# Two key tiles' sums move from GpSimd to VectorE, and a merge moves forward on GpSimd's queue

## The chip, the core and the metric

One core of a Trainium2 chip. The metric is the device time of one execution in microseconds, median of several runs. Five engines matter here: TensorE (PE, with its weight loads as PEld), VectorE (DVE), ScalarE (ACT), GpSimd (POOL) and SyncE (SP), which only issues DMAs. GpSimd issues DMAs too, among them ones that add to what lies at the target. The engines run their own instruction lists in order and meet through semaphores.

## What is computed

Cross attention with grouped heads, a residual and a layer norm, all in 32-bit floats. x is 4 x 1024 rows of 1024, the context 4 x 1601 rows of 1024. There are 32 query heads of 32 columns and 8 key/value heads; 4 query heads share one.

```
q = x @ Wq + bq;  k = ctx @ Wk + bk;  v = ctx @ Wv + bv
scores = einsum('bkgld,bksd->bkgls', q, k) / sqrt(32) + mask
attn = softmax(scores, axis=-1)
out = einsum('bkgls,bksd->bkgld', attn, v)
y = out @ Wo + bo + x
return (y - mean(y)) * rsqrt(var(y) + 1e-6) * gamma + beta
```

## The kernel before

Three stages follow one another: `project` (q, k and v, split in high and low parts, to DRAM), `attend`, and `output` (normalisation by the softmax sums, the projection by Wo, residual and layer norm). The change lies in `attend` (from line 418).

`attend` makes NSTEP = 64 steps. A step is one block of LQ = 512 queries of one batch and one key/value head with its G = 4 query heads; it runs over the ST = 13 tiles of 128 keys (the last has 65). Four steps are a quad; a loop runs over the quads, with the first and the last written out beside it, so its 14 rounds have 13 back edges.

TensorE's work in a step is written out by hand in the string ORDER (line 429). Each letter is one piece:

- L: logits of one tile and one head, transposed (keys on partitions, 512 queries), one matmul of line 789 into one of three banks. ScalarE takes the exponential of each (line 933) into `weights`.
- S: one half of the scores of 128 queries and one head (line 744, two matmuls), for the step that follows: they are needed only for the row maxima. VectorE reduces each half to its maximum (line 880). There are two score buffers, one for each half, so that score k waits for the maximum of score k-2 (line 739). There are 32 in a step, k = 0 to 31, and VectorE takes them in the same order; row m lies 6 rows (LEAD) ahead. Behind the sixteenth row the two halves are joined (line 884, `row_max`).
- M: one tile of weights times v (line 799, four heads, `mixed`).
- P: the denominators of the step before, by ones times `sum_pool` (line 799, `logit<-sum_pool,ones`).
- T: the maxima turned, for the next step's shift (line 775); ScalarE and VectorE make its two parts (lines 939 and 888).

The softmax's sum over keys takes two ways. The tiles REST = (2, 5, 8, 11) are added by DMA: GpSimd issues three accumulating transfers of 1 MB a step, of tiles 5, 8 and 11 onto the buffer of tile 2 (`add_rest`, line 671). The other nine, POOL = (0, 1, 3, 4, 6, 7, 9, 10, 12), are added by GpSimd itself into `sum_pool`, which has two buffers, one for even steps and one for odd: eight additions of 128 x 2048 (line 660), the first of tiles 0 and 1, each later one of a further tile onto the sum. A last accumulating transfer, `merge` (line 678), adds the buffer of tile 2 to `sum_pool`; it waits for the eighth addition and for the third transfer (lines 675 and 676). P waits for it. On GpSimd's queue the merge of a step stands behind the first addition of the step that follows (lines 685 to 687).

The POOL tiles have a ring of four weight buffers, the REST tiles 5, 8 and 11 a ring of two, tile 2 two of its own. Ahead of the first exponential of a tile ScalarE waits until the tile that lay in its buffer has been mixed and added (lines 925 to 930): tile 6 takes the buffer of tile 0 of the same step, tile 4 that of tile 12 of the step before, tile 11 that of tile 5.

VectorE's list of a step is the 32 maxima, with `row_max` and one `copy_lo` among them (lines 891 to 898).

Of the kernel before, what the change touches and what calls it, by code (L numbers as in the profile page):

```python
# [22 lines left out]
ALU = mybir.AluOpType  # L23
# [394 lines left out]
def attend(nc, mask_flat, q_dram, k_dram, v_dram, a_dram, d_dram, ident, mask_size, wo, wo_early):  # L418
# [5 lines left out]
    POOL = tuple(st for st in range(ST) if st not in REST)  # L424
    RINGS = (4, 2)
    BASES = 2
    NPOOL = len(POOL) - 1

    ORDER = "LLLSLSLLSLMSLLSLMMSLLSLLSLSLLSLMMSLLSLLSLSLLSLMMSLLSLLSLSLLSLPMMLSLSLLLSLSTMMLLSLLSLSLLSLSLLSLMMSLS"
    FIRST_MIX = 1  # L430
# [45 lines left out]
    with ExitStack() as held:  # L476
# [13 lines left out]
        half_max = [sb(f"half_max{i}", [P, G, NLT, 2]) for i in range(2)]  # L490
        row_max = [sb(f"row_max{i}", [P, G, NLT]) for i in range(2)]
        parts_t = sb("parts_t", [NROW, 2, P], F32R)
        weights = [sb(f"weights{i}", [P, G, LQ]) for i in range(BASES + sum(RINGS))]
        sum_pool = [sb(f"sum_pool{i}", [P, G, LQ]) for i in range(2)]
        ones = sb("ones", [P, HD])
        mixed_sb = [sb(f"mixed_sb{i}", [P, LQ]) for i in range(2)]
# [25 lines left out]
        shift_in = [sem(f"shift_in{i}") for i in range(QB)]  # L522
        logit_done = sem("logit_done")
        exp_done = sem("exp_done")
        pool_added = sem("pool_added")
        pool_seen = sem("pool_seen")
        rest_added = sem("rest_added")
# [113 lines left out]
        @block.gpsimd  # L641
        def _(pool):

            nc.gpsimd.memset(ones[:], 1.0).then_inc(const_done, 1)
            for i, k in enumerate(k_sb):
                pool.wait_ge(const_done, 1 + i)
                nc.gpsimd.memset(k[STACK:SHIFT, :].bitcast(F32), 1.0).then_inc(const_done, 1)

            def add(quad, s, n):

                step, st = quad * QUAD + s, POOL[n + 1]
                w = min(P, S - st * P)
                pool.wait_ge(exp_done, quad * (QUAD * ST * G) + (s * ST + st + 1) * G)
                if n == 0:
                    pool.wait_ge(denom_done, step + 1)
                    first = weights[buffer(s, POOL[0])]
                else:
                    pool.wait_ge(pool_added, step * NPOOL + n)
                    first = sum_pool[s % 2]
                nc.gpsimd.tensor_tensor(sum_pool[s % 2][0:w], first[0:w], weights[buffer(s, st)][0:w], ALU.add).then_inc(pool_added, 1)  # L660

            def add_rest(quad, s, k):

                step, st = quad * QUAD + s, REST[k]
                pool.wait_ge(exp_done, quad * (QUAD * ST * G) + (s * ST + st + 1) * G)
                if k == 1:
                    pool.wait_ge(mix_done, quad * (QUAD * ST) + (s * ST + REST[0] + 1 + MIX0))
                else:
                    pool.wait_ge(rest_added, step * (16 * (len(REST) - 1)) + 16 * (k - 1))
                pool.sem_inc(pool_seen, 1)  # L670
                pool.dma_start(weights[buffer(s, REST[0])][:], weights[buffer(s, st)][:], accum_op=ALU.add).then_inc(rest_added, 16)  # L671

            def merge(step, s):

                pool.wait_ge(pool_added, step * NPOOL + NPOOL)
                pool.wait_ge(rest_added, step * (16 * (len(REST) - 1)) + 16 * (len(REST) - 1))
                pool.sem_inc(pool_seen, 1)
                pool.dma_start(sum_pool[s % 2][:], weights[buffer(s % QUAD, REST[0])][:], accum_op=ALU.add).then_inc(rest_merged, 16)

            def sums(quad, s, first=False):  # L680
                for n in range(NPOOL):
                    for k, st in enumerate(REST):
                        if k and POOL[n] < st < POOL[n + 1]:
                            add_rest(quad, s, k)
                    add(quad, s, n)
                    if n == 0 and not first:
                        merge(quad * QUAD + (s - 1), s - 1)

            pool.wait_ge(flag_done, 1)
            any_mask = pool.value_load(flag[0:1, 0:1], min_val=0, max_val=1)  # L690

            def clamp_max(a, lts):
                for lt in lts:
                    pool.wait_ge(mask_in[lt], a * 16 + 16)

                    pool.sem_inc(mask_max_seen, 1)
                    nc.gpsimd.tensor_scalar(mask_max[:, lt, :], mask_max[:, lt, :], -FAR, None, ALU.max).then_inc(mask_ready[lt], KVH // QUAD)

            def clamp_exp(a):
                pool.wait_ge(mask_exp_in, a * (16 * NLT) + 16 * NLT)  # L700

                pool.sem_inc(mask_exp_seen, 1)

                nc.gpsimd.tensor_scalar(mask_exp[:], mask_exp[:], -FAR, None, ALU.max).then_inc(mask_exp_ready, KVH // QUAD)

            def queries(a, first=False, final=False):
                with pool.If(any_mask > 0):
                    clamp_exp(a)
                for n in range(KVH):
                    if n >= KVH - 2 and not final:  # L710
                        with pool.If(any_mask > 0):
                            clamp_max(a + 1, range(0, 2) if n == KVH - 2 else range(2, NLT))
                    sums(a * (KVH // QUAD) + n // QUAD, n % QUAD, first and n == 0)

            with pool.If(any_mask > 0):
                clamp_max(0, range(NLT))
            queries(0, first=True)
            with pool.Fori(1, NLQ - 1) as a:
                queries(a)
            queries(NLQ - 1, final=True)  # L720
            merge(NSTEP - 1, QUAD - 1)
# [144 lines left out]
        @block.vector  # L866
        def _(dve):
            dve.sem_inc(max_done, MAX0)
            nc.vector.tensor_reduce(count, mask_size[:], mybir.AxisListType.X, ALU.max).then_inc(count_done, 1)
            dve.wait_ge(count_done, 1)  # L870
            nc.vector.tensor_scalar(count, count, 0.0, None, ALU.not_equal).then_inc(count_done, 1)
            dve.wait_ge(total_done, 1)
            nc.vector.tensor_scalar(flag[:], mixed[0:1, 0:1], 0.0, None, ALU.not_equal).then_inc(flag_done, 1)
            dve.wait_ge(const_done, 1 + QB)

            def maxima(quad, m, j):
                k = m % NROW
                n = quad * (2 * QUAD * NROW) + 2 * m
                dve.wait_ge(score_done, n + (j + 1))
                nc.vector.tensor_reduce(half_max[m // NROW % 2][:, k % G, k // G, j:j + 1], score[j][:, :, 0:HALVES[j][2]], mybir.AxisListType.XY, ALU.max).then_inc(max_done, 1)  # L880
                if k == NROW - 1 and j:
                    step, par = quad * QUAD + m // NROW, m // NROW % 2
                    dve.wait_ge(max_done, n + (2 + MAX0))
                    nc.vector.tensor_reduce(row_max[par][:], half_max[par][:], mybir.AxisListType.X, ALU.max).then_inc(row_done, 1)

            def copy_lo(step):
                dve.wait_ge(hi_copied, step + 1)
                nc.vector.scalar_tensor_tensor(out=parts_t[:, 1, :], in0=logit[TURN % BANKS][0:NROW, 0:P], scalar=-1.0, in1=parts_t[:, 0, :].bitcast(F32),
                                               op0=ALU.mult, op1=ALU.subtract).then_inc(lo_copied, 1)

            def quad_steps(quad, first=False, last=False):
                for s in range(QUAD):
                    for k in range(2 * NROW):
                        m = NROW * (s + 1) + LEAD + k // 2
                        if k == LO_AT and not (last and s == QUAD - 1):
                            copy_lo(quad * QUAD + (s + 1))
                        if not (last and m >= QUAD * NROW):
                            maxima(quad, m, k % 2)

            for m in range(NROW + LEAD):  # L900
                for j in range(2):
                    maxima(0, m, j)
                if m == NROW + 3:
                    copy_lo(0)
            quad_steps(0, first=True)
            with dve.Fori(1, NQUAD - 1) as quad:
                quad_steps(quad)
            quad_steps(NQUAD - 1, last=True)

        @block.scalar  # L910
        def _(act):
# [4 lines left out]
            def exponents(quad, s, u):  # L916
# [3 lines left out]
                if h == 0 and not (isinstance(quad, int) and quad == 0 and before < 0):  # L920

                    if st == REST[0]:
                        act.wait_ge(rest_merged, quad * (16 * QUAD) + (16 * before + 16))
                    else:
                        act.wait_ge(mix_done, quad * (QUAD * ST) + (before * ST + old + 1 + MIX0))

                        if old in POOL:
                            act.wait_ge(pool_added, quad * (QUAD * NPOOL) + (before * NPOOL + max(POOL.index(old), 1)))
                        else:
                            act.wait_ge(rest_added, quad * (QUAD * 16 * (len(REST) - 1)) + 16 * (before * (len(REST) - 1) + REST.index(old)))  # L930
                act.wait_ge(logit_done, quad * (QUAD * ST * G) + ((s * ST + st) * G + h + 1 + LOGITS0))
# [313 lines left out]
```

## Time and profile before

| | |
|---|---|
| runs of the kernel | 3967.89 us median (3964.56 to 3978.52) |
| the profiled execution | 3971.06 us, span 3969.4 us, mean granted clock 0.963 |
| attention stage | about 807 to 3559 us of the span |
| busy: PE, PEld | 3806.3 us (96%), 2407.2 us (61%) |
| busy: DVE, ACT, POOL | 2502.5 us (63%), 2037.3 us (51%), 2905.9 us (73%) |
| maxima, line 880 | 2048, 1895.0 us busy |
| additions, line 660 | 512, 2124.8 and 304.3 us busy |

Matmuls are pipelined and their ends are modelled, so a busy PE is not a PE at its peak. A row of a timeline has the start, the time, engine and line, the operation with its tiles and forms and how many were joined; a bracket holds the idle time of the engine before it and what ended it. Waits are by engine and line: who waited for whom, the sum in us, how often, and the longest.

### The profile page before, as it was taken

To read this page: it belongs to the slowest core of one execution; us is meant where nothing else is said; L and a number is where in the kernel's file an instruction comes from. 1 tells how busy PE (TensorE), PEld (TensorE's weight loads), DVE (VectorE), ACT (ScalarE), POOL (GpSimd) and SP (SyncE) were. 2 spreads that over 40 slices of the span, in tenths; PEclk is the share of its full clock that TensorE was granted. 3 is DMA by queue.
4 is the path that set the end of the run, shared out by engine and by line. 5 is a ranking of instruction groups with operands and counts; after the bars stand their busy time and mean duration, and the time that the engine had idled before them with its cause. 6 is when DMAs were issued, how large, how long until landed. Compare 5 with 4: busy or idle time off the path is not lost. (4 is left out here: it accounts for less than half of the span.)

```text
span 3969.4 us, 66216 instructions
## 1 busy us (share of the span) xinstructions
PE 3806.3 (96%) x20274; PEld 2407.2 (61%) x20274; DVE 2502.5 (63%) x2890; ACT 2037.3 (51%) x3854; POOL 2905.9 (73%) x1108
## 2 busy tenths in 40 slices
PE   8999999799999999999999999999999999967998
PEld 7998888555555555555555555555555555525887
DVE  3334444477767676676777767677676767715666
ACT  2222111056666666666666666666666666641110
POOL 1111111169989899999999999999999999973664
PEclk9999999789999999999999999999999999977999
DMA  5445555547667666766766766666766766655664
GB/s 176 143 139 184 205 200 183 140 94 154 147 132 153 139 141 135 154 137 136 153 144 143 154 135 145 148 145 140 154 137 143 153 135 145 127 139 177 191 196 132
DMA packets 286020, 598.38 MB, mean 151 GB/s; under 512 B 126848, under 2 KB 164096, under 8 KB 252928
## 3 DMA queue, kind: packets, MB, share of 16 engines
q0 software_dynamic: 58368, 339.25, 38.2%
q1 hardware_dynamic: 223056, 245.09, 23.1%
q10 hardware_dynamic: 4272, 9.96, 0.7%
q8 instruction: 175, 2.87, 0.3%
q14 instruction: 149, 1.22, 0.1%
HBM read 236.11 MB, written 88.60 MB: 82 GB/s over the span
## 5 line engine op out<-in xcount | busy, mean ns | idle before, releaser
L880 DVE TENSOR_REDUCE half_max<-score 128x1 f32<-128x800 f32 (+1 forms) x2048 | 1895.0, 986 | 799.5 <-PE score L744 797.3
L933 ACT ACTIVATE weights<-logit 128x512 f32<-128x512 f32 (+1 forms) x3328 | 1736.2, 603 | 855.6 <-PE logit L789 831.4
L660 POOL TENSOR_TENSOR sum_pool<-sum_pool,weights 128x2048 f32<-128x2048 f32 (+1 forms) x448 | 2124.8, 4743 | 40.8 <-ACT weights L933 21.4
L789 PE MATMUL logit<-q_sb,k_sb 98*128 98x512 f32 (+1 forms) x3328 | 1207.4, 420 | 39.8 <-issue 37.2
L744 PE MATMUL score<-k_sb,q_sb 96*128 96x400 f32 (+1 forms) x4096 | 1225.8, 382 | 15.4 <-DMA k_sb<-k_parts 10.6
L744 PEld LDWEIGHTS score<-k_sb,q_sb 96*128 96x128 f32 x4096 | 703.0, 195 | 581.3 <-DVE half_max L880 399.2
L799 PE MATMUL mixed<-weights,v_sb 128*32 128x512 f32 x6656 | 825.0, 610 | 0.7 <-ACT weights L933 0.7
L789 PEld LDWEIGHTS logit<-q_sb,k_sb 98*128 98x128 f32 (+1 forms) x3328 | 618.1, 189 | 280.7 <-issue 151.3
L799 PEld LDWEIGHTS mixed<-weights,v_sb 128*32 128x32 f32 x6656 | 178.8, 110 | 402.2 <-ACT weights L933 223.2
L660 POOL TENSOR_TENSOR sum_pool<-weights 128x2048 f32<-128x2048 f32 x64 | 304.3, 4754 | 114.2 <-ACT weights L933 110.3
L405 POOL DMA_DIRECT2D q_parts<-o_hi x64 | 34.5, 540 | 299.1 <-DMA q_parts<-o_lo 141.6
L1103 PE MATMUL acc<-wo_hi,a_hi 128*128 128x512 f32 x512 | 202.5, 395 | 44.6 <-DVE a_lo L1158 37.7
L308 ACT ACTIVATE o_hi<-summed,bq_scaled 128x512 fp32r<-128x512 f32 x64 | 44.1, 689 | 312.6 <-PE summed L228 312.6
L1103 PE MATMUL acc<-wo_hi,a_lo 128*128 128x512 f32 x512 | 201.6, 394 | 0.0
L1103 PE MATMUL acc<-wo_lo,a_hi 128*128 128x512 f32 x512 | 201.4, 393 | 0.0
L362 DVE TENSOR_SCALAR full<-summed,bq_scaled 128x512 f32<-128x512 f32 x64 | 48.1, 751 | 197.8 <-ACT o_hi L308 197.8
L1212 POOL TENSOR_TENSOR total<-total,beta_row 128x1024 f32<-128x1024 f32 x32 | 102.2, 3193 | 95.5 <-DVE total L1179 95.5
L288 ACT CAST t_hi<-turned 128x512 fp32r<-128x512 f32 x168 | 95.3, 584 | 141.1 <-PE turned L223 140.9
L671 POOL DMA_DIRECT2D weights<-weights x192 | 166.6, 868 | 0.0
L1205 POOL TENSOR_TENSOR total<-total,bo_row 128x1024 f32<-128x1024 f32 x32 | 90.6, 2834 | 80.4 <-DMA total<-in_x 80.1
L411 POOL DMA_DIRECT2D v_rows<-v_out x52 | 28.1, 540 | 162.6 <-DMA v_rows<-v_out 103.8
L333 DVE TENSOR_TENSOR t_lo<-turned,t_hi 128x512 fp32r<-128x512 f32 x168 | 113.0, 685 | 41.8 <-ACT t_hi L288 41.6
(80 smaller groups left out, 2654.4 us busy)
## 6 DMA issues: line engine op xcount, KB each, us to landing
weights<-weights POOLq DMA_DIRECT2D x192, 1024.0 KB, 7.5
sum_pool<-weights POOLq DMA_DIRECT2D x64, 1024.0 KB, 7.3
q_sb<-q_parts SPq DMA_DIRECT2D x192, 256.0 KB, 3.9
k_sb<-k_parts SPq DMA_DIRECT2D x192, 200.1 KB, 6.3
rows<-in_ctx SPq DMA_DIRECT2D x26, 1024.0 KB, 5.2
landing<-in_mask_Bx1xSxS_ff SPq DMA_DIRECT2D x32, 800.5 KB, 5.2
rows<-in_x SPq DMA_DIRECT2D x16, 1024.0 KB, 5.3
q_parts<-o_hi POOLq DMA_DIRECT2D x64, 256.0 KB, 2.3
```

The lines of the kernel that those rows point to most:

```text
L288: nc.scalar.copy(t_hi[par][:, t, :], turned[t % 2][:]).then_inc(hi_done, 1)
L333: nc.vector.tensor_tensor(t_lo[par][:, t, :], turned[t % 2][:], t_hi[par][:, t, :].bitcast(F32), ALU.subtract).then_inc(lo_done, 1)
L660: nc.gpsimd.tensor_tensor(sum_pool[s % 2][0:w], first[0:w], weights[buffer(s, st)][0:w], ALU.add).then_inc(pool_added, 1)
L671: pool.dma_start(weights[buffer(s, REST[0])][:], weights[buffer(s, st)][:], accum_op=ALU.add).then_inc(rest_added, 16)
L744: last = nc.tensor.matmul(score[j][:, c, 0:w], q_sb[buf][0:STACK, h, lt * P:(lt + 1) * P], k_sb[buf][0:STACK, start:start + w], start=True ...
L789: last = nc.tensor.matmul(bank[0:w, :], k_sb[s][:, keys], q_sb[s][:, h, :], start=True, stop=not masked, skip_group_check=masked)
L799: last = nc.tensor.matmul(out[h * HD:(h + 1) * HD, :], lhs, rhs[0:w, h, :], start=start, stop=stop)
L880: nc.vector.tensor_reduce(half_max[m // NROW % 2][:, k % G, k // G, j:j + 1], score[j][:, :, 0:HALVES[j][2]], mybir.AxisListType.XY, ALU.m ...
L933: nc.scalar.activation(weights[buffer(s, st)][0:w, h, :], logit[u % BANKS][0:w, :], ACT.Exp).then_inc(exp_done, 1)
L1103: last = nc.tensor.matmul(acc[j * NT + t][:, n, :], a[:, k, cols], w[:, k, out_cols], start=(k == 0 and m == 0), stop=(k == KVH - 1 and m ...
L1205: nc.gpsimd.tensor_tensor(total[r][:], total[r][:], bo_row[:], ALU.add).then_inc(resid_done, 1)
L1212: nc.gpsimd.tensor_tensor(total[r][:], total[r][:], beta_row[:], ALU.add).then_inc(final, 1)
```

## The change

The first two POOL tiles, 0 and 1, are added by VectorE into `sum_pool`, one head at a time: a reduction over the two buffers, 512 sums of two for each partition. For that the weight buffers become slices of one tensor. The four reductions stand in VectorE's list ahead of the maxima k = 6, 8, 10 and 12. GpSimd's first addition is now that of tile 3 onto `sum_pool`, and it waits for the four reductions; seven additions are left. The merge of the step before is issued ahead of all additions of a step. ScalarE's wait for tiles 0 and 1 is now for the reductions.

```diff
-    NPOOL = len(POOL) - 1
+    NPOOL = len(POOL) - 2
+    PAIR_AT = (6, 8, 10, 12)
...
-        weights = [sb(f"weights{i}", [P, G, LQ]) for i in range(BASES + sum(RINGS))]
+        all_weights = sb("weights", [P, BASES + sum(RINGS), G, LQ])
+        weights = [all_weights[:, i] for i in range(BASES + sum(RINGS))]
...
             def add(quad, s, n):
 
-                step, st = quad * QUAD + s, POOL[n + 1]
+                step, st = quad * QUAD + s, POOL[n + 2]
                 w = min(P, S - st * P)
                 pool.wait_ge(exp_done, quad * (QUAD * ST * G) + (s * ST + st + 1) * G)
                 if n == 0:
-                    pool.wait_ge(denom_done, step + 1)
-                    first = weights[buffer(s, POOL[0])]
+                    pool.wait_ge(pair_added, step * G + G)
                 else:
                     pool.wait_ge(pool_added, step * NPOOL + n)
-                    first = sum_pool[s % 2]
-                nc.gpsimd.tensor_tensor(sum_pool[s % 2][0:w], first[0:w], weights[buffer(s, st)][0:w], ALU.add).then_inc(pool_added, 1)
+                nc.gpsimd.tensor_tensor(sum_pool[s % 2][0:w], sum_pool[s % 2][0:w], weights[buffer(s, st)][0:w], ALU.add).then_inc(pool_added, 1)
...
             def sums(quad, s, first=False):
+                if not first:
+                    merge(quad * QUAD + (s - 1), s - 1)
                 for n in range(NPOOL):
                     for k, st in enumerate(REST):
-                        if k and POOL[n] < st < POOL[n + 1]:
+                        if k and POOL[n + 1] < st < POOL[n + 2]:
                             add_rest(quad, s, k)
                     add(quad, s, n)
-                    if n == 0 and not first:
-                        merge(quad * QUAD + (s - 1), s - 1)
...
+            def add_pair(quad, s, h):
+
+                step = quad * QUAD + s
+                if h == 0:
+                    dve.wait_ge(exp_done, quad * (QUAD * ST * G) + (s * ST + POOL[1] + 1) * G)
+                    dve.wait_ge(denom_done, step + 1)
+                pair = sorted(buffer(s, st) for st in POOL[:2])
+                both = all_weights[:, pair[0]:pair[1] + 1:pair[1] - pair[0], h, :]
+                nc.vector.tensor_reduce(sum_pool[s % 2][:, h, :], both.rearrange("p b l -> p l b"), mybir.AxisListType.X, ALU.add).then_inc(pair_added, 1)
...
+                        if k in PAIR_AT:
+                            add_pair(quad, s, PAIR_AT.index(k))
...
-                        if old in POOL:
-                            act.wait_ge(pool_added, quad * (QUAD * NPOOL) + (before * NPOOL + max(POOL.index(old), 1)))
+                        if old in POOL[:2]:
+                            act.wait_ge(pair_added, quad * (QUAD * G) + (before * G + G))
+                        elif old in POOL:
+                            act.wait_ge(pool_added, quad * (QUAD * NPOOL) + (before * NPOOL + POOL.index(old) - 1))
```

## Rows read from the trace of the kernel before

**Rows 1.** Waits of the attention stage, 1000 to 3400 us.
```profile
DVE half_max L880 <- PE score L744: 711.7, 424, 5.6
PEld score L744 <- DVE half_max L880: 338.5, 864, 0.8
...
POOL sum_pool L660 <- ACT weights L933: 66.3, 28, 5.4
POOL sum_pool L678 <- DMA weights<-weights: 56.4, 36, 2.7
PE logit L789 <- issue: 37.2, 13, 4.6
...
ACT weights L933 <- POOL sum_pool L660: 7.9, 3, 3.2
```
**Rows 2.** VectorE's timeline, 1130 to 1230 us; then all `row_max` with first and last start.
```profile
1132.14 0.19 DVE L884 TENSOR_REDUCE row_max<-half_max 128x16 f32<-128x32 f32 x1
...
1183.40 0.19 DVE L884 TENSOR_REDUCE row_max<-half_max 128x16 f32<-128x32 f32 x1
...
1224.57 0.19 DVE L884 TENSOR_REDUCE row_max<-half_max 128x16 f32<-128x32 f32 x1
...
L884 DVE TENSOR_REDUCE row_max<-half_max x64: 185/186/189, 807.0 to 3481.9; 128x16 f32<-128x32 f32 x64
```
**Rows 3.** VectorE's timeline in a regular step, around 2070 us.
```profile
2069.03 4.59 DVE L880 TENSOR_REDUCE half_max<-score 128x1 f32<-128x804 f32 x5 [1.60 <-PE score L744]
2075.21 4.59 DVE L880 TENSOR_REDUCE half_max<-score 128x1 f32<-128x800 f32 x5 [1.58 <-PE score L744]
```
**Rows 4.** Groups by shape, 1000 to 3400 us: busy us, mean ns of one; idle us.
```profile
L880 DVE TENSOR_REDUCE half_max<-score 128x1 f32<-128x800 f32 x900 | 885.4, 984 | 467.2 <-PE score L744 467.0
...
L884 DVE TENSOR_REDUCE row_max<-half_max 128x16 f32<-128x32 f32 x57 | 10.6, 186 | 2.0
```
**Rows 5.** TensorE's timeline in the same regular step, 2060 to 2100 us.
```profile
2060.62 0.98 PE L789 MATMUL logit<-q_sb,k_sb 98*128 98x512 f32 x3
...
2070.98 0.63 PE L744 MATMUL score<-k_sb,q_sb 96*128 96x400 f32 x2
2071.45 0.63 PE L789 MATMUL logit<-q_sb,k_sb 98*128 98x512 f32 x2
...
2077.63 0.64 PE L789 MATMUL logit<-q_sb,k_sb 98*128 98x512 f32 x2
2078.11 0.58 PE L744 MATMUL score<-k_sb,q_sb 96*128 96x400 f32 x2
...
2095.03 0.40 PE L789 MATMUL logit<-q_sb,k_sb 98*128 98x512 f32 x1
```
**Rows 6.** GpSimd's timeline in the last two steps, 3440 to 3560 us.
```profile
3469.38 9.91 POOL L660 TENSOR_TENSOR sum_pool<-sum_pool,weights 128x2048 f32<-128x2048 f32 x2
...
3499.45 0.86 POOL L671 DMA_DIRECT2D weights<-weights  x1
3500.04 4.88 POOL L660 TENSOR_TENSOR sum_pool<-sum_pool,weights 65x2048 f32<-65x2048 f32 x1
...
3509.69 9.88 POOL L660 TENSOR_TENSOR sum_pool<-sum_pool,weights 128x2048 f32<-128x2048 f32 x2
...
3547.17 0.87 POOL L678 DMA_DIRECT2D sum_pool<-weights  x1 [2.11 <-DMA weights<-weights]
```
**Rows 7.** Line 671's accumulating transfers, from issue to landing.
```profile
DMA to landing us min/median/max: 6.9/7.5/12.2
```
**Rows 8.** TensorE's timeline in the last step.
```profile
3498.04 2.43 PE L789 MATMUL logit<-q_sb,k_sb 98*128 98x512 f32 x5 [0.22 <-ACT weights L933]
...
3554.25 1.94 PE L799 MATMUL logit<-sum_pool,ones 128*32 128x512 f32 x8 [17.45 <-DMA sum_pool<-weights]
```
**Rows 9.** Line 1212's additions in the output stage: duration in ns, shortest, median, longest.
```profile
L1212 POOL TENSOR_TENSOR total<-total,beta_row x32: 2327/2390/4381, 3625.1 to 3962.3; 128x1024 f32<-128x1024 f32 x32
```

More of the change, by code:

```diff
@@ L524, in attend @@
         exp_done = sem("exp_done")
+        pair_added = sem("pair_added")
         pool_added = sem("pool_added")
```

## The prediction

> **What bounds the kernel now.** I read the waits of the attention stage first [rows 1]. VectorE and TensorE wait for each other: VectorE's score maxima wait 711.7 us for scores, TensorE's weight loads for scores wait 338.5 us for maxima (864 times). GpSimd, the engine that the change relieves, is waited for only three times, 7.9 us in all (ScalarE's exponentials), and waits itself for exponentials (66.3 us) and for its accumulating transfers (56.4 us). So it is nearly full, but it holds nobody up.
>
> Next the length of a step, from one row maximum to the next [rows 2]: 1183.40 to 1224.57 is 41.17 us, a regular step; 1132.14 to 1183.40 is 51.26 us, a step with the loop's back edge. From 807.0 to 3481.9 there are 63 steps in 2674.9 us, 82 us more than 63 regular ones; that belongs to the 13 back edges, where TensorE stands in "issue", 37.2 us in 13 waits [rows 1].
>
> Then VectorE inside one regular step [rows 3]. Between two pairs of mixes it reduces five score halves without a gap: 4.59 us for five of 0.984 us [rows 4], so one starts (4.59 - 0.984) / 4 = 0.90 us after another. It then idles 1.58 us (the bracket) while TensorE mixes. Score k must wait for maximum k-2, since there are two score buffers, and TensorE works in the order of its list. Numbered within the step, the group at 2069.03 is maxima 5 to 9, the next 10 to 14. Maximum 6 ends at 2069.03 + 0.90 + 0.984 = 2070.91 and score 8 starts at 2070.98 [rows 5]; maximum 12 ends at 2075.21 + 1.80 + 0.984 = 2077.99 and score 14 starts at 2078.11. **In these stretches VectorE sets TensorE's pace**; its idle time is in the mixes alone.
>
> GpSimd does eight additions a step in a cycle that, where nothing holds it, takes 3509.69 - 3469.38 = 40.3 us [rows 6], under the 41.17 of the step.
>
> **The change part by part.** *The price of one pair reduction.* No row shows it: 1024 elements read, 512 written, from SBUF, four times a step. Nearest are the other two reductions [rows 4]: 800 elements in 984 ns, 32 elements in 186 ns, thus 1.039 ns an element; 1024 elements give 186 + 992 x 1.039 = 1217 ns. Back to back a reduction overlaps its neighbour by 0.984 - 0.90 = 0.083, so a pair pushes what follows by 1.13 us. Below: if only the 512 outputs counted, 186 + 480 x 1.039 - 83 = 0.60 us. Above: if all 186 ns of the small one were the price of its 16 groups of two, 512 groups would take 5.95 us. I take 1.13: the 800-element row is nearest in length, and at the small row a group cannot cost much unless the fixed part is nothing. A gain I exclude, since VectorE only gets work.
>
> A rule speaks against this price. The rows show reductions of 0.984 us starting every 0.90 us [rows 3, 4]. The Trainium skill, "VectorE: DVE Perf Modes", section "The DRAIN you can't avoid", says that each operation is followed by a flush of about its duration less 266 ns in which the next doesn't start. By it a pair would hold VectorE 1.217 + 0.951 = 2.17 us and the sum below would be 4 x 2.17 - 1.68 = 7.0 us a step, 441 us (estimates from the page); the trace disagrees, as no such flush stands between the maxima.
>
> *Where the four pairs fall.* They stand ahead of maxima 6, 8, 10 and 12. Their own waits (exponentials of tile 1, denominators of two steps before) are met long before. By the views of VectorE and TensorE [rows 3, 5]:
> - Pair 0 delays maximum 6 and with it score 8: TensorE +1.13.
> - Pair 1 delays maximum 8, now 2.26 late. Score 10 comes behind the mixes and doesn't feel it.
> - Pair 2: VectorE's slot behind maximum 9, free at 2069.03 + 5 x 0.90 = 2073.53 before, is free at 2075.79, with the pair 2076.92. Maximum 10 started at 2075.21, so it is 1.71 late: of three pairs the idle time has taken 2075.21 - 2073.53 = 1.68.
> - Pair 3 goes to 2078.05 + 1.80 = 2079.85 at its slot's end (done 2079.94); maximum 12 and score 14 are 2.84 late, and nothing behind catches up, as the next mixes start that much later.
>
> So **4 x 1.13 - 1.68 = 2.84 us a step**. It holds in steps 0 to 62, 63 steps (the last has no maxima): 179 us. With 0.60 only pairs 0 and 3 show, 1.2 us a step, 76 us; with 5.95, 4 x 5.95 - 1.68 = 22 us, 1390 us. If the overlap of 0.083 fails, 4 x 1.217 - 1.58 = 3.3 us, 207 us.
>
> *GpSimd's removed addition* (4.9 us in rows 6) is worth nothing on the path: 40.3 us was under the step already, and the waits for GpSimd add up to 7.9 us. If that cover were gone, it would cost what GpSimd's cycle exceeds the step by; with seven additions the cycle shrinks instead. What it does after: its first addition waits for pair 3, at 2079.94 - 2060.62 = 19.3 us after the step's first logit [rows 5]. Seven additions and three issued transfers take 3469.38 to 3500.04 + 4.88, 35.5 us [rows 6], until 54.9, which is 10.9 in the next step of 44.0 us.
>
> *The waits that move.* ScalarE's exponential of tile 4 needs that last addition; its logit ran at about 2071.7 [rows 5], 11.1 after the start and 12.2 now: 1.3 us to spare. Tile 6 now waits for the pairs: its logit, the second at 2077.63, moves with score 13 by 1.71 to about 2079.6, ends near 80.0, and the pairs are done at 2079.94; behind that exponential stand ScalarE's later ones, but nothing is lost by these rows. Tile 11 needs the first accumulating transfer, issued behind two additions, 9.9 after pair 3 [rows 6], and landed 7.5 later (6.9 to 12.2) [rows 7], at 17.4; its logit at 2095.03 + 2.84 [rows 5] stands 17.9 behind the pair: 0.5 to spare. Costs nothing, but thinly.
>
> *The merge in front.* Issued at 10.9 it must first wait for the transfer of tile 11, issued 5.5 earlier (the row at 3499.45 against the last addition's end) and landing at 12.9. On POOL's queue only the additions stand behind it, and they wait for pair 3 until 19.3 anyway; SP's queue is not touched. It lands within 12.2 more in the worst of rows 7, before the denominators: they stand behind score 19, one group of five (6.18) behind score 14, 17.5 + 6.2 + 2.84 = 26.5 into the step. Free. **At the end** it is not free: in the last step there are no maxima, the pairs are early, and the seven additions wait for the merge. The last step's logits begin about 3497.2 (the row at 3498.04 is its third to seventh) [rows 8]. Before, the seven ran from 3509.69 [rows 6], 12.5 after that; now from 12.9 + 0.6 = 13.5. The final merge at 3547.17 [rows 6] and the denominators at 3554.25 [rows 8] move by +1 us.
>
> *Back edges.* The change moves transfers against them. Bounds: all 82 us gone, or each like the longest, 51.26 - 41.17 = 10.1 x 13 = 131, so +49. I take none.
>
> **Sum.** 179 + 1 = 180 us on the profiled execution's 3971.06 (span 3969.4), 4151; this execution is 3.2 above the median of the runs, so 4148 us.
>
> **Rivals.**
> 1. *Tile 11's transfer becomes the wait* on ScalarE: 0.5 us to spare, and landings up to 12.2 [rows 7]. One us a step gives 62 more, 4210. Against: the median landing. 0.10.
> 2. *VectorE and GpSimd block each other on SBUF.* GpSimd's additions of the output stage have a median of 2390 ns but a longest of 4381 [rows 9], beside VectorE's two-operand work. Here only pair 0 would meet an addition: it wants to start 9.3 into the step, the last addition ends at 10.9: 1.6 x 62 = 99 more, 4247. Against: a pair reduction reads one operand. 0.04. The Trainium skill, "SBUF — State Buffer", section "SBUF: two separate sides", has the pair of ports as an exclusive lock, taken by VectorE only in a two-port mode or with two SBUF inputs; by that rule this rival falls; rows 9 agree that there is a lock, and no row shows a reduction beside an addition with both in SBUF.
> 3. *A pair holds VectorE for its own duration once more* before the next reduction can start: 4 x 2.43 - 1.68 = 8.0 a step, 506 us, 4475. Against: the maxima overlap [rows 3]. 0.02. The Trainium skill, "VectorE: DVE Perf Modes", section "The DRAIN you can't avoid", has such a rule, with the 441 us above.
> 4. *The price per group is high* (1.5 us and up: over 4.3 a step, 4240 or more): 0.05; *it is low* (0.8 or less: two pairs show, 1.6 a step, 4070 or less): 0.02.
> 5. *The pairs hide altogether*, because VectorE has idle time: 3968 + 1 = 3969, as before. Against: the idle time lies behind the mixes, three of four places don't. The same would come if the change didn't move the bound either way. 0.04.
> 6. **Faster:** the pairs hide and the back edges, met by other transfers, lose their 82 us: 3968 - 82 + 1 = 3887. It decides only if the pairs cost under 82 / 63 = 1.3 us a step. 0.03.
>
> My forecast has 0.70. The range runs from 4080, which takes a price near 0.9 with somewhat shorter back edges, to 4260, which takes rivals 1 and 2 and the unoverlapped price with longer back edges; outside are rivals 3, 4, 5 and 6. About 0.3% (12 us) can be told from no change: faster 0.03, same 0.04, slower 0.93.
>
> **What would show it.** Regular steps near 44.0 us; pair reductions of 1.2 us at four places; the maxima's group of five at 5 to 9 with two of them inside, TensorE's weight loads waiting more for VectorE; GpSimd idle some 6 us a step, waiting for VectorE; stretches without pairs (maxima 15 and on) unchanged. Wrong if regular steps stay at 41.2, if ScalarE waits for GpSimd's transfers, or if a pair's duration is far from 1.2 us.

## The result and the profile after

The changed kernel takes 4255.15 us (median, 4228.94 to 4259.03) against 3973.20 for the kernel before, measured beside it: a ratio of 1.0692, with a 95% interval of 1.065 to 1.0735. That is slower by 282 us, where the prediction had 180 and a range that ends at 4260.

The waits of the changed kernel's attention stage, 1000 to 3400 us (sum in us, how often, longest), to be read beside [rows 1]:

```profile
DVE half_max L881 <- PE score L745: 640.6, 351, 7.5
PEld score L745 <- DVE half_max L881: 457.8, 826, 1.5
POOL sum_pool L661 <- DVE sum_pool L895: 318.8, 51, 15.5
POOL sum_pool L679 <- DMA weights<-weights: 261.4, 50, 7.1
...
PE score L745 <- DVE half_max L881: 118.2, 141, 1.1
...
PE logit L790 <- issue: 69.2, 12, 6.5
```
VectorE waits less for scores than before, TensorE's weight loads wait more for the maxima (457.8 against 338.5), and its score matmuls, which hardly waited for VectorE, now wait 118.2 us. GpSimd has become an engine that waits: 318.8 us for the pairs, 261.4 for the transfer ahead of its merge. Nobody waits for an instruction of GpSimd in this stretch any more. TensorE's "issue" waits, one at each back edge, went from 37.2 us in 13 to 69.2 in 12: 2.9 to 5.8 us each.

VectorE's timeline in one regular step of the changed kernel (start, time, form and count):

```profile
2209.46 0.19 DVE L885 TENSOR_REDUCE row_max<-half_max 128x16 f32<-128x32 f32 x1
...
2233.63 1.00 DVE L881 TENSOR_REDUCE half_max<-score 128x1 f32<-128x804 f32 x1 [1.59 <-PE score L745]
2234.54 1.25 DVE L895 TENSOR_REDUCE sum_pool<-weights 128x512 f32<-128x1024 f32 x1
2235.71 1.88 DVE L881 TENSOR_REDUCE half_max<-score 128x1 f32<-128x800 f32 x2
2237.51 1.24 DVE L895 TENSOR_REDUCE sum_pool<-weights 128x512 f32<-128x1024 f32 x1
2238.67 1.88 DVE L881 TENSOR_REDUCE half_max<-score 128x1 f32<-128x800 f32 x2
2240.47 1.24 DVE L895 TENSOR_REDUCE sum_pool<-weights 128x512 f32<-128x1024 f32 x1
2241.63 1.88 DVE L881 TENSOR_REDUCE half_max<-score 128x1 f32<-128x800 f32 x2
2243.43 1.24 DVE L895 TENSOR_REDUCE sum_pool<-weights 128x512 f32<-128x1024 f32 x1
2244.59 2.78 DVE L881 TENSOR_REDUCE half_max<-score 128x1 f32<-128x800 f32 x3
2248.95 4.59 DVE L881 TENSOR_REDUCE half_max<-score 128x1 f32<-128x804 f32 x5 [1.58 <-PE score L745]
2253.58 0.19 DVE L885 TENSOR_REDUCE row_max<-half_max 128x16 f32<-128x32 f32 x1
```
The row maxima are 2253.58 - 2209.46 = 44.12 us apart, where [rows 2] has 41.17. The four pairs (L895) lie inside the run of maxima 5 to 14, and VectorE has no gap from 2233.63 to 2247.37: the 1.58 us that it idled behind the mixes between maxima 9 and 10 [rows 3] are gone, those behind maximum 14 are still there (the bracket at 2248.95).

The groups of the same stretch, to be read beside [rows 4] and [rows 6] (busy us, mean ns of one; idle us):

```profile
L661 POOL TENSOR_TENSOR sum_pool<-sum_pool,weights 128x2048 f32<-128x2048 f32 x305 | 1427.0, 4679 | 331.6 <-DVE sum_pool L895 318.8
...
L881 DVE TENSOR_REDUCE half_max<-score 128x1 f32<-128x800 f32 x812 | 797.6, 982 | 392.8 <-PE score L745 392.4
...
L895 DVE TENSOR_REDUCE sum_pool<-weights 128x512 f32<-128x1024 f32 x204 | 253.4, 1242 | 0.0
```
A pair takes 1242 ns. From the start of one to the maximum behind it are 2235.71 - 2234.54 = 1.17 us. GpSimd's additions are no longer than before.

What the 63 intervals between row maxima add up to, the 13 with a back edge apart from the 50 others (worked out from the starts of the `row_max` reductions in each profile):

| us | before | after | difference |
|---|---|---|---|
| regular step | 41.15 | 44.12 | 2.97, x 63 = 187 |
| 13 back edges, over the regular step | 86 | 148 | 62 |
| the 50 others, over the regular step | -4 | 29 | 33 |
| sum of 63 | 2674.9 | 2956.9 | 282 |

The steps with a back edge, 43.2 to 51.3 us before, are now 50.7 to 57.9. Of the 50 others, 22 are over 44.6: they are 45.0 to 47.1 us long, and in each of them the profile has TensorE's granted clock at 0.50 for a stretch, as in none of the other 28 but the very first. The prediction had the first row; it bounded the second and took it at nothing, and the third was not in it. All before and behind these intervals is the same within 3 us.

The end of the attention stage, first GpSimd, then TensorE:

```profile
3795.05 9.59 POOL L661 TENSOR_TENSOR sum_pool<-sum_pool,weights 128x2048 f32<-128x2048 f32 x2
...
3832.22 0.88 POOL L679 DMA_DIRECT2D sum_pool<-weights  x1 [2.10 <-DMA weights<-weights]
```
```profile
3839.29 1.93 PE L800 MATMUL logit<-sum_pool,ones 128*32 128x512 f32 x8 [18.34 <-DMA sum_pool<-weights]
```
The last step's seven additions now start behind the merge, and the denominators come 57.0 us behind the row of logits at 3782.29 that answers to 3498.04, where it was 56.2 [rows 8].

### The profile page after: what moved, and what is told of

Read it like the earlier page. It is cut to its first block and busy times, and to the rows that moved or that the text cites. A ratio compares the mean times of both kernels' runs of the same rounds, so it can differ in the third digit from the quotient of the medians.

```text
span 4253.7 us, 66416 instructions
## 1 busy us (share of the span) xinstructions
PE 3904.3 (92%) x20274; PEld 2425.1 (57%) x20274; DVE 2795.2 (66%) x3146; ACT 2052.5 (48%) x3854; POOL 2613.0 (61%) x1044
## 5 line engine op out<-in xcount | busy, mean ns | idle before, releaser
L745 PE MATMUL score<-k_sb,q_sb 96*128 96x400 f32 (+1 forms) x4096 | 1244.8, 386 | 163.2 <-DVE half_max L881 147.4
L800 PE MATMUL mixed<-weights,v_sb 128*32 128x512 f32 x6656 | 870.6, 640 | 0.7 <-ACT weights L948 0.7
L895 DVE TENSOR_REDUCE sum_pool<-weights 128x512 f32<-128x1024 f32 x256 | 317.7, 1242 | 14.9 <-ACT weights L948 14.9
L679 POOL DMA_DIRECT2D sum_pool<-weights x64 | 56.2, 877 | 330.2 <-DMA weights<-weights 316.6
L1118 PE MATMUL acc<-wo_hi,a_hi 128*128 128x512 f32 x512 | 202.3, 395 | 44.3 <-DVE a_lo L1173 37.2
L308 ACT ACTIVATE o_hi<-summed,bq_scaled 128x512 fp32r<-128x512 f32 x64 | 44.1, 689 | 312.4 <-PE summed L228 312.4
```

The source lines that it names most:

```text
L745: last = nc.tensor.matmul(score[j][:, c, 0:w], q_sb[buf][0:STACK, h, lt * P:(lt + 1) * P], k_sb[buf][0:STACK, start:start + w], start=True ...
L800: last = nc.tensor.matmul(out[h * HD:(h + 1) * HD, :], lhs, rhs[0:w, h, :], start=start, stop=stop)
L895: nc.vector.tensor_reduce(sum_pool[s % 2][:, h, :], both.rearrange("p b l -> p l b"), mybir.AxisListType.X, ALU.add).then_inc(pair_added, 1)
L1118: last = nc.tensor.matmul(acc[j * NT + t][:, n, :], a[:, k, cols], w[:, k, out_cols], start=(k == 0 and m == 0), stop=(k == KVH - 1 and m ...
```

## The experiments

The theory: the pairs cost what VectorE's idle time behind the mixes doesn't take; the rest comes from TensorE's gaps through the granted clock, and from the back edges, which now meet the transfer of tile 8. The rivals: the new waits and GpSimd's lateness; the merge; a clock or back edges that have nothing to do with the change.

**The pairs' time alone.** The order, the waits and the seven additions stay:

```diff
-                both = all_weights[:, pair[0]:pair[1] + 1:pair[1] - pair[0], h, :]
-                nc.vector.tensor_reduce(sum_pool[s % 2][:, h, :], both.rearrange("p b l -> p l b"), ...
+                both = all_weights[:, pair[0]:pair[1] + 1:pair[1] - pair[0], h, 0:8]
+                nc.vector.tensor_reduce(sum_pool[s % 2][:, h, 0:8], both.rearrange("p b l -> p l b"), ...
```

> The changed kernel, but each pair reduction covers 8 of its 512 columns, so that the order, the waits, the seven additions and the merge in front all stay and only VectorE's time for the pairs goes (the sum lacks most of tiles 0 and 1; sum_pool is set to zero once). Theory, the pairs' time in the stretches that VectorE paces: a regular step falls from 44.1 to 41.2 to 41.5 us, 63 x 2.9 = 183 us, and the total to 4255 - 183 = 4072 or less; with the steps whose clock fell behind a gap back to normal, 3975 to 4045, the rest being back edges that meet other transfers. Rival, the new waits or GpSimd's lateness: regular steps stay near 44 us and the total stays above 4200.

Measured 4030.33 us (4023.06 to 4041.43), ratio to before 1.014 (1.0108 to 1.0172). The regular step is 41.30 us. The group of its pairs, 1000 to 3400 us:

```profile
L899 DVE TENSOR_REDUCE sum_pool<-weights 128x8 f32<-128x16 f32 x219 | 35.0, 160 | 0.0
```
So the order, the new waits and the seven additions, with the 160 ns that are left of each pair, cost 0.15 us a step; the pairs' time is the rest of the 2.97. GpSimd's lateness is tested only in part, since shorter pairs also let it begin earlier: in 1000 to 3400 us it waits 138.2 us for them, not 318.8. Of the 56 us that remain, some 46 lie in the back edges: they are 132 us over 13 regular steps, against 86 before and 148 in the changed kernel.

**The pairs behind the mixes.**

```diff
-    PAIR_AT = (6, 8, 10, 12)
+    PAIR_AT = (5, 5, 10, 10)
...
-                        if k in PAIR_AT:
-                            add_pair(quad, s, PAIR_AT.index(k))
+                        for h in range(G):
+                            if k == PAIR_AT[h]:
+                                add_pair(quad, s, h)
```

> The changed kernel with the pairs ahead of maxima 5, 5, 10 and 10, the first behind two mixes. Theory, a pair costs only what VectorE's idle time behind the mixes doesn't take: twice (2 x 1.16 - 1.68) = 1.3 us a step instead of 2.96, regular steps of 42.5 us, 63 x 1.66 = 105 us less: 4150, and down to 4090 if the back edges and the clock recover with it. Rival, the pairs cost their time wherever they stand: 4240 to 4270.

Measured 4056.17 us (4039.98 to 4061.55), ratio 1.0212 (1.0188 to 1.0235). VectorE's timeline in a step:

```profile
2004.74 2.40 DVE L895 TENSOR_REDUCE sum_pool<-weights 128x512 f32<-128x1024 f32 x2
2007.06 4.58 DVE L881 TENSOR_REDUCE half_max<-score 128x1 f32<-128x804 f32 x5
2011.57 2.39 DVE L895 TENSOR_REDUCE sum_pool<-weights 128x512 f32<-128x1024 f32 x2
2013.87 4.58 DVE L881 TENSOR_REDUCE half_max<-score 128x1 f32<-128x800 f32 x5
2020.03 4.60 DVE L881 TENSOR_REDUCE half_max<-score 128x1 f32<-128x804 f32 x5 [1.58 <-PE score L745]
```
Two pairs end where the maxima can begin, twice, and the maxima then run in fives as before. The regular step is 42.42 us, 1.27 over before; 1.3 was expected. The total fell by 199 and not by 105, below the expected 4090: no step but the back edges is over 42.9 any more, and the back edges stand at 76 us over the regular step, where they stood at 86 before the change. This is the best of the versions with the pairs on VectorE, and still 2.1% slower than the kernel before.

**The merge alone.** In the kernel before:

```diff
             def sums(quad, s, first=False):
+                if not first:
+                    merge(quad * QUAD + (s - 1), s - 1)
                 for n in range(NPOOL):
...
                     add(quad, s, n)
-                    if n == 0 and not first:
-                        merge(quad * QUAD + (s - 1), s - 1)
```

> The kernel before with the merge alone moved in front of its eight additions. Theory: in the changed kernel the merge's wait for tile 11's transfer is free only because the first addition waits for the pairs anyway; here it stands bare. GpSimd's cycle of 40.3 us gets the 2.1 to 2.7 us between its last addition and that landing, 42.4 to 43.0 us, over the step's 41.2: 1.2 to 1.8 us in each of 48 steps without a back edge, 4030 to 4060 in all. Rival, the move costs nothing by itself: 3955 to 3990.

Measured 4205.48 us (4199.20 to 4208.95), ratio 1.0586 (1.0562 to 1.061): a miss, as the move costs 231 us and not 60 to 90. GpSimd's timeline, and two of the waits of 1000 to 3400 us:

```profile
2019.84 0.89 POOL L671 DMA_DIRECT2D weights<-weights  x1
2020.43 4.93 POOL L660 TENSOR_TENSOR sum_pool<-sum_pool,weights 65x2048 f32<-65x2048 f32 x1
2031.59 0.87 POOL L678 DMA_DIRECT2D sum_pool<-weights  x1 [6.23 <-DMA weights<-weights]
2032.18 4.82 POOL L660 TENSOR_TENSOR sum_pool<-weights 128x2048 f32<-128x2048 f32 x1
...
2077.57 0.87 POOL L678 DMA_DIRECT2D sum_pool<-weights  x1 [5.66 <-DMA weights<-weights]
```
```profile
POOL sum_pool L678 <- DMA weights<-weights: 288.7, 51, 7.1
...
ACT weights L933 <- POOL sum_pool L660: 176.5, 53, 7.7
```
The mechanism is the expected one, the size is not: the transfer of tile 11, issued at 2019.84, lets the merge go only at 2031.59, 11.8 us later, and GpSimd waits 288.7 / 51 = 5.7 us each time, not 2.1 to 2.7. I had taken the median landing of all 192 transfers, 7.5 us [rows 7], for the one that is issued at the end of a step; the 64 of tile 11 alone land after 10.8 us in the median in the kernel before, and after 10.6 here. GpSimd's cycle is then 2077.57 - 2031.59 = 46.0 us, and ScalarE waits for it (176.5 us). In the changed kernel the same wait is as long (261.4 / 50 = 5.2 us) and costs nothing, because the pairs hold the first addition up longer still.

**The merge back in its place**, with the pairs on VectorE (the diff above, turned round):

> The changed kernel with the merge put back behind the first addition. Theory: the first addition waits for pair 3, some 19 us into the step, so the merge goes out at about 24 us and lands at 31.5, while the denominators want it at 27.3: TensorE waits about 4 us in each step, regular steps of 47 to 49 us, 4400 to 4550 in all. Rival, the place of the merge doesn't matter once the pairs hold the additions up: 4240 to 4270.

Measured 4521.42 us (4502.93 to 4529.91), ratio 1.1353 (1.13 to 1.1406): 266 us slower than the changed kernel. GpSimd's first addition and merge, then the denominators on TensorE:

```profile
2063.01 4.56 POOL L661 TENSOR_TENSOR sum_pool<-sum_pool,weights 128x2048 f32<-128x2048 f32 x1 [17.25 <-DVE sum_pool L895]
2067.51 0.86 POOL L679 DMA_DIRECT2D sum_pool<-weights  x1
```
```profile
2021.74 1.06 PE L800 MATMUL logit<-sum_pool,ones 128*32 128x512 f32 x8 [0.63 <-DMA sum_pool<-weights]
...
2074.48 1.93 PE L800 MATMUL logit<-sum_pool,ones 128*32 128x512 f32 x8 [3.53 <-DMA sum_pool<-weights]
```
The addition begins when the pairs are done and the merge follows at 2067.51; TensorE stands 3.53 us before the denominators (0.63 us a step earlier). Over 1000 to 3400 us these are 123.1 us in 45 waits, 2.7 us each where 4 were expected, and yet the steps are longer than the expected 47 to 49 us: without the back edges their median is 50.2, and in 45 of these 50 the granted clock falls to 0.50 for a stretch. So the total lies in its range, but its sum was not the one that I gave. The merge in front is no gain of the change but what the late first addition needs: each place of the merge suits only its own order of additions.

**Tile 8's transfer one addition earlier**, in the changed kernel:

```diff
-                        if k and POOL[n + 1] < st < POOL[n + 2]:
+                        if k and n == {5: 2, 8: 3, 11: 6}[st]:
```

> The changed kernel with the accumulating transfer of tile 8 issued one addition (4.7 us) earlier, so that it has landed when the loop's back edge comes. Theory, TensorE's wait at the 13 back edges went from 2.9 to 5.8 us and the low clock behind it got longer because that transfer is then in flight: back-edge steps fall from 50.7 to 57.9 towards 46 to 54 us, 4190 to 4225 in all. Rival, the transfer has no part in it: 4245 to 4265, the same back-edge steps.

Measured 4222.41 us (4185.15 to 4242.70), ratio 1.0594 (1.0534 to 1.0655), 33 us less than the changed kernel; the four runs overlap with those of the changed kernel (4228.94 to 4259.03), so it is the waits and not the total that decide here. First the changed kernel at one back edge (GpSimd's transfers of tiles 8 and 11, and TensorE's wait), then the back edges' waits of this version:

```profile
1175.58 0.85 POOL L672 DMA_DIRECT2D weights<-weights  x1
...
1187.31 0.88 POOL L672 DMA_DIRECT2D weights<-weights  x1 [1.62 <-issue]
```
```profile
1187.38 1.64 PE L790 MATMUL logit<-q_sb,k_sb 98*128 98x512 f32 x3 [6.50 <-issue]
```
```profile
PE logit L790 <- issue: 37.6, 12, 3.3
```
In the changed kernel TensorE waits from 1180.88 to 1187.38, and tile 8's transfer of 1 MB, issued at 1175.58, is under way when that begins. In this version, with the transfer issued earlier, 37.6 us in 12 waits are left, 3.1 us each, near the 2.9 of before. What TensorE waits for there stands among the DMA packets: some are of the kind "instruction" (q8, 16 KB each). First the changed kernel at this edge, from 1180.88 to 1182.88 us and from 1182.88 to 1184.88, then this version from 1178.50 to 1180.50, just ahead of its wait (queue and kind: packets, MB, share of the time of 16 DMA engines; q0 holds GpSimd's transfers):

```profile
q0 software_dynamic: 33, 0.16, 53.7%
```
```profile
q8 instruction: 2, 0.03, 12.6%
```
```profile
q8 instruction: 2, 0.03, 11.0%
```
In the first two microseconds of the changed kernel's wait no packet of q8 starts. At all its 13 back edges the first one starts 1.8 to 2.1 us into the wait, within 0.3 us of the end of tile 8's last packet on q0. In this version it starts 1.0 to 1.8 us ahead of the wait. In all nine profiles TensorE goes on 1.6 to 2.7 us after the last packet of q8 has ended. So the instructions come late because their packets stand behind those of the transfer; that q8 is TensorE's queue is inferred from these times.

The waits went as expected. The back-edge steps themselves did not get near 46: in the profiled run, the slowest of the four, they are 53.3 to 54.9 us, as the low clock behind the wait stays (134 us over regular steps, of which the waits are 41).

**TensorE kept busy in the gaps**, in the changed kernel:

```diff
-                last = nc.tensor.matmul(bank[0:w, :], k_sb[s][:, keys], q_sb[s][:, h, :], start=True, ...
+                for _ in range({14: 5, 24: 4}.get(n, 1)):
+                    last = nc.tensor.matmul(bank[0:w, :], k_sb[s][:, keys], q_sb[s][:, h, :], start=True, ...
```

What it is aimed at, in the step of the changed kernel from 2023.74 to 2069.46 (45.72 us): TensorE's scores and mixes, and then the granted clock (the column behind POOL; 0.50 is 1.2 GHz, 1.00 is 2.4 GHz):

```profile
2051.02 0.63 PE L745 MATMUL score<-k_sb,q_sb 96*128 96x400 f32 x2 [1.12 <-DVE half_max L881]
...
2056.95 0.63 PE L745 MATMUL score<-k_sb,q_sb 96*128 96x400 f32 x2 [0.32 <-DVE half_max L881]
...
2059.90 0.79 PE L745 MATMUL score<-k_sb,q_sb 96*128 96x400 f32 x2 [0.95 <-DVE half_max L881]
...
2061.05 3.18 PE L800 MATMUL mixed<-weights,v_sb 128*32 128x512 f32 x16
```
```profile
2059.00:2061.00 2.00, 1.10 (x3) 0.59 (x3) 2.00 (x3) 0.84 (x2) 1.96 (x1) 0.80 0.17 33
2061.00:2063.00 2.00, 2.00 (x13) 0.59 (x16) 0.72 (x1) 0.60 (x1) 2.00 (x1) 0.50 0.00 0
...
2065.00:2067.00 2.00, 2.00 (x10) 1.38 (x9) 2.00 (x3) 1.94 (x5) 2.00 (x1) 1.00 0.00 0
```
Behind waits of 1.12, 0.32 and 0.95 us for the maxima the clock falls to 0.50 near 2060; the sixteen mix matmuls take 3.18 us where they take 1.92 at the full clock, and from 2065 on it is back at 1.00.

> The changed kernel with TensorE kept busy where it waits for VectorE behind the pairs: the logits ahead of score 8 are computed five times and those ahead of score 14 four times into the same bank (same result). Theory on the clock: the steps of 45 to 47 us and the longer slow stretch behind the back edges come from a granted clock that falls after these gaps; the filled gaps cost nothing, regular steps stay at 44.1, the 45 to 47 us steps go to 44.1 (33 us) and the total to 4190 to 4225. Rival, the clock falls for another reason: the same steps of 45 to 47 us, 4245 to 4275. If the repeated matmuls don't fit the gaps, regular steps grow beyond 44.3.

Measured 4204.04 us (4197.34 to 4217.25), ratio 1.0571 (1.0523 to 1.0619). From the waits of 1000 to 3400 us:

```profile
PE logit L791 <- issue: 69.7, 12, 6.7
PE score L745 <- DVE half_max L882: 39.6, 156, 0.3
```
The regular step is 44.12 us as it was, so the repeated matmuls fit the gaps. The score matmuls wait 39.6 us for VectorE where they waited 118.2, and **no step without a back edge is over 44.6 us any more** (22 were): the 33 us are gone. The profiled 63 steps together fell by 44.5 us, these 33 and 12 of the back edges (148 to 136); the medians fell by 51. The waits at the back edges are untouched, 69.7 us in 12.

**Both together**, the filled gaps and the earlier transfer:

> The filled gaps together with tile 8's transfer one addition earlier. Theory, the two are separate terms: what is left over the kernel before is 63 x 2.96 = 186 us and back edges as they were, 4150 to 4185. Rival, the low clock behind the back edge has nothing to do with the gaps: 4200 to 4235.

Measured 4167.66 us (4155.01 to 4169.81), ratio 1.0468 (1.0425 to 1.0512). Its waits at the back edges:

```profile
PE logit L791 <- issue: 42.8, 13, 3.5
```
The back edges stand at 92 us over the regular step, against 86 before, and the other steps, but two, at the regular 44.1. What is left over the kernel before is 190 us measured beside it (4167.66 - 3977.85), against 63 x 2.97 = 187. So the pairs' time is a term of its own, and the theory's range holds. At the back edges, however, the two are not separate (us in the 13 steps, by the profiles):

| | over the regular step | of this TensorE's waits | the rest | time at a granted clock of 0.50 |
|---|---|---|---|---|
| before | 86 | 37 | 49 | 116 |
| changed | 148 | 76 | 72 | 208 |
| tile 8 earlier | 134 | 41 | 93 | 218 |
| gaps filled | 136 | 76 | 60 | 164 |
| both | 92 | 43 | 49 | 116 |

Tile 8 alone takes 14 us off, the filled gaps alone 12, both together 56. With the short wait but the gaps left, the clock is low for no less time than in the changed kernel; only when both are mended is it as before. By the medians of the totals, 33 and 51 us alone and 87 together, the two would pass for a sum. As the profile of tile 8 alone is of its slowest run, how much they share stays open.

## Why the prediction was right, and where its sum fell short

- **The bound**: right. VectorE's maxima pace TensorE between the mixes; with 8 of 512 columns in a pair the step is back at 41.3 us.
- **The pair's price**: 1217 ns taken from two rows, 1242 measured; a pair pushes its neighbour by 1.17 us, with 1.13 taken. So 4 x 1.17 - 1.68 = 3.0 a step, against 2.97 measured and 2.84 predicted. This term came to 187 us where the prediction had 179.
- **Where they fall**: right. Pairs 0, 2 and 3 show up as TensorE's waits for scores 8, 12 and 14, pair 1 doesn't; the idle time takes 1.68 / 1.17, nearly one and a half. Behind the mixes, twice two pairs cost 1.27 as the same working gives.
- **The page's flush**: the Trainium skill, "VectorE: DVE Perf Modes", section "The DRAIN you can't avoid", is the rule by which the prediction worked out 7.0 us a step; 2.97 was measured, and pairs and maxima overlap (1242 ns of work, 1.17 us to the next start). The prediction left out that the section itself excepts a next operation that is not held, which starts earlier. So the measurement contradicts the rule as the prediction put it, while that exception fits it.
- **VectorE and GpSimd blocking each other**: not seen. The pair at 2234.54 runs beside the addition that GpSimd began at 2230.62; that one takes 4.92 us and the pair 1.25, as without. Over the whole trace 33 of the 64 additions of tile 12 ran beside a pair, and took 4.90 us in the mean; the 31 others took 4.89. The Trainium skill, "SBUF — State Buffer", section "Who interferes with whom", says that on trn2 a reduction never contends with GpSimd; the trace agrees.
- **Tile 11's transfer as a wait on ScalarE**: did not come. None of the changed kernel's waits in 1000 to 3400 us is ScalarE's for a transfer.
- **The merge in front and the end**: free in the steps, as predicted, and +0.8 us at the end with +1 predicted. But that it was free hung on the pairs more than I knew: tile 11's transfer lands after 10.1 us in the median in the changed kernel, not after the 7.5 that I put in, harmless here and dear by itself.
- **The range**: that 4255 lies inside it, 5 us below its end, is in part luck. The end at 4260 was to hold rivals 1 and 2 and a dearer pair beside longer back edges. None of the first three came. The room was taken up by back edges and a clock that the sum had at nothing: 95 of the 282 us.
- **The step that failed: "Back edges ... I take none."** The bound of +49 there was passed: +62. The prediction named the moved transfers and didn't follow them. Tile 8's, by its own times, went out behind four additions from pair 3 on, about 39.5 us into a step of 44.0 and 4.5 us ahead of the back edge, and with its 7.5 us it had to be under way there. That gives 2.9 us more of waiting at each of 13 edges, 38 us of the 62; tile 8 going earlier undoes 35 of these. The other 23 or so lie behind the wait, with more time at the low clock, and tile 8 alone doesn't undo them.
- **A term that was missing**: the granted clock. The prediction priced the gaps that it put into TensorE's list at their own length alone. Behind them the clock fell to 1.2 GHz in 22 other steps, 33 us, and it stayed low for longer behind the back edges. Filling the gaps took the first away whole and shortened the second (208 to 164 us at 0.50 in the back-edge steps).

## What to carry to other kernels

An engine that is 63% busy can still be the one that paces a stretch: put added work where its idle time is, not where its average has room, and count it there pair by pair. When a change moves DMA issues in time, follow each large one to the places where an engine fetches its next instructions or loops, and give a landing the duration of that place and not the median. And when a stall is put into TensorE's list, price what the clock does behind it as a term of its own.

## What the runs showed of the hardware that was not expected

- An accumulating transfer of 1 MB that is issued 5.3 to 5.5 us ahead of the wait at a loop's back edge lengthens it from 2.9 to 5.8 us; issued one addition earlier, 3.1 us are left. It does so by being ahead of the packets of the instruction queue. With the merge put back in its place, a transfer issued 0.8 to 1.1 us ahead of the wait is under way during the whole of it at seven back edges; but its packets start behind those of the instruction queue, and these waits are only 1.6 to 3.0 us.
- Behind three gaps of 1.12, 0.32 and 0.95 us the granted clock fell to 1.2 GHz in some steps and not in others with the same gaps: 2236.74, 2242.66 and 2245.62 have the same waits (1.12, 0.33 and 0.96) in a step of 44.12 us. What decides between them is open.
- Without the pairs' time the back edges are still long (132 us over regular steps). Tile 8's transfer is late there too, as GpSimd still waits for its merge, and the first packet of the instruction queue starts 0.3 to 3.1 us into the waits; that version was not run with tile 8 earlier.
